# Graph attention in split float32: row scaling behind the value products, projections of the next batch inside the turn

## The diff under test

The row scaling of the probabilities is gone. The unscaled exponentials are transposed and multiplied, and the factors of four heads, repeated over 32 columns each, are transposed (R) and multiplied onto the 128 x 256 sum of those heads on VectorE (OV), after which ScalarE and GpSimd split it into hi and lo (H). The values' hi and lo parts stand side by side in one stationary operand, so a head takes four value matmuls; the lo products land on partitions 64 to 127 of another half of the bank, are copied down by ScalarE and added by VectorE. The products of two heads share 64 partitions. The bias matmuls have 128-row operands, zero but for two rows. A batch's input transpose and its query and key projections (stage N) and the scores of its first two heads are made in the turn before its attention. Steps go by one head where they went by two, the graph layers' score product is cut into three chunks with two buffers, and adjacency is loaded a second time for its transpose. Each step waits by a table for the last user of its bank.

```diff
-    VAL = [0, 128, 224, 352]
-    SLOT = [VAL[j] - HD * j for j in range(PER)]
-    VW = VAL[-1] + HD
+    VW = 7 * HD
+    HEAD_AT = 3 * HD
...
-        pt_lo = qk_part[:, 1, :, :]
-
+        xt_hi = sb("xt_hi", [P, HC, N], F32R)
+        xt_lo = sb("xt_lo", [P, HC, N], F32R)
...
-        v_hi = sb("v_hi", [P, NT, HC, VW], F32R)
-        v_lo = sb("v_lo", [P, NT, HC, VW], F32R)
+        bias_row = sb("bias_row", [P, H], F32R)
+        bias_of = sb("bias_of", [P, len(BIAS)], F32R)
+        v_both = sb("v_both", [P, NT, PAIRS, VW], F32R)
+        heads_lo = sb("heads_lo", [P, N])
+        heads = sb("heads", [P, N])
+        factors_out = heads_lo
...
-        C_STEPS = {"zc", "affine", "residual", "store"}
+        STAGE = {"N": 0, "A": 1, "B": 2, "C": 3}
+        STAGE_OF = {"XT": "N", "QK": "N", "V": "A", "S": "A", "N": "A", "R": "A", "T": "A", "PV": "A", "OV": "A", "H": "A", "O": "A",
+                    "LN": "A", "adj": "A", "keep": "B", "AT": "B", "ht": "B", "m": "B", "lin": "B", "u": "B", "e": "B",
+                    "ctx": "B", "z": "B", "zc": "C", "affine": "C", "residual": "C", "store": "C"}
+        AHEAD = {("S", 0), ("S", 1)}
         ORDERS = {
             "sp": [
-                ("XT",), ("QK", 0), ("QK", 1), ("QK", 2), ("store",), ("V",), ("AT",),
+                ("AT",), ("QK", 0), ("XT",), ("store",), ("QK", 1), ("adj",), ("V",), ("QK", 2),
             ],
             "pe": [
-                ("XT",), ("QK", 0), ("QK", 1), ("ht", 0), ("QK", 2), ("m", 0, 0), ("S", 0), ("m", 0, 1),
-                ("m", 0, 2), ("S", 1), ("V",), ("u", 0), ("S", 2), ("lin", 0), ("T", 0), ("ctx", 0), ("T", 1),
-                ("PV", 0), ("S", 3), ("ht", 1), ("PV", 1), ("T", 2), ("S", 4), ("m", 1, 0), ("lin", 1), ("T", 3),
-                ("S", 5), ("PV", 2), ("m", 1, 1), ("m", 1, 2), ("PV", 3), ("T", 4), ("u", 1), ("PV", 4), ("T", 5),
-                ("PV", 5), ("O",), ("ctx", 1), ("AT",),
+                ("V",), ("T", 0), ("S", 2), ("T", 1), ("S", 3), ("PV", 0), ("ht", 0), ("S", 4), ("AT",),
+                ("m", 0, 0), ("S", 5), ("m", 0, 1), ("T", 2), ("XT",), ("lin", 0), ("T", 3), ("PV", 1), ("S", 6),
+                ("PV", 2), ("QK", 0), ("m", 0, 2), ("PV", 3), ("R", 0), ("u", 0, 0), ("S", 7), ("T", 4), ("T", 5),
+                ("u", 0, 1), ("S", 8), ("u", 0, 2), ("T", 6), ("PV", 4), ("T", 7), ("PV", 5), ("ctx", 0), ("PV", 6),
+                ("T", 8), ("S", 9), ("PV", 7), ("S", 10), ("ht", 1), ("QK", 1), ("S", 11), ("R", 1), ("m", 1, 0),
+                ("m", 1, 1), ("lin", 1), ("m", 1, 2), ("S", 0), ("u", 1, 0), ("T", 9), ("T", 10), ("PV", 8),
+                ("u", 1, 1), ("u", 1, 2), ("PV", 9), ("PV", 10), ("T", 11), ("S", 1), ("QK", 2), ("PV", 11),
+                ("R", 2), ("ctx", 1), ("O",),
             ],
             "act": [
-                ("XT",), ("QK", 0), ("zc",), ("QK", 1), ("ht", 0), ("QK", 2), ("m", 0, 0), ("m", 0, 1),
-                ("m", 0, 2), ("S", 0), ("S", 1), ("V",), ("u", 0), ("e", 0), ("lin", 0), ("T", 0), ("S", 2),
-                ("z", 0), ("T", 1), ("ht", 1), ("S", 3), ("T", 2), ("PV", 1), ("m", 1, 0), ("S", 4), ("lin", 1),
-                ("T", 3), ("S", 5), ("m", 1, 1), ("m", 1, 2), ("PV", 3), ("T", 4), ("T", 5), ("u", 1), ("PV", 5),
-                ("e", 1), ("AT",),
+                ("V",), ("T", 0), ("zc",), ("T", 1), ("ht", 0), ("AT",), ("S", 2), ("m", 0, 0), ("S", 3), ("XT",),
+                ("S", 4), ("m", 0, 1), ("T", 2), ("S", 5), ("lin", 0), ("T", 3), ("S", 6), ("QK", 0), ("OV", 0),
+                ("m", 0, 2), ("T", 4), ("T", 5), ("S", 7), ("u", 0), ("e", 0), ("T", 6), ("S", 8), ("H", 0),
+                ("T", 7), ("z", 0), ("T", 8), ("ht", 1), ("QK", 1), ("OV", 1), ("S", 9), ("m", 1, 0), ("m", 1, 1),
+                ("S", 10), ("S", 11), ("lin", 1), ("m", 1, 2), ("H", 1), ("T", 9), ("T", 10), ("u", 1), ("T", 11),
+                ("e", 1), ("QK", 2), ("OV", 2), ("H", 2), ("S", 0), ("S", 1),
             ],
             "dve": [
-                ("XT",), ("zc",), ("QK", 0), ("QK", 1), ("ht", 0), ("residual",), ("S", 0), ("m", 0, 0), ("S", 1),
-                ("m", 0, 1), ("m", 0, 2), ("QK", 2), ("store",), ("N", 0), ("u", 0), ("V",), ("N", 1), ("e", 0),
-                ("lin", 0), ("S", 2), ("ctx", 0), ("T", 0), ("z", 0), ("N", 2), ("T", 1), ("S", 3), ("ht", 1),
-                ("S", 4), ("N", 3), ("PV", 1), ("T", 2), ("m", 1, 0), ("S", 5), ("lin", 1), ("T", 3), ("N", 4),
-                ("m", 1, 1), ("m", 1, 2), ("PV", 3), ("T", 4), ("N", 5), ("u", 1), ("T", 5), ("PV", 5), ("e", 1),
-                ("O",), ("ctx", 1), ("LN",),
+                ("zc",), ("V",), ("T", 0), ("S", 2), ("ht", 0), ("S", 3), ("T", 1), ("S", 4), ("S", 5), ("m", 0, 0),
+                ("residual",), ("XT",), ("T", 2), ("store",), ("S", 6), ("m", 0, 1), ("lin", 0), ("N", 0), ("T", 3),
+                ("QK", 0), ("OV", 0), ("m", 0, 2), ("S", 7), ("T", 4), ("u", 0), ("T", 5), ("S", 8), ("e", 0),
+                ("N", 1), ("ctx", 0), ("T", 6), ("z", 0), ("T", 7), ("S", 9), ("S", 10), ("T", 8), ("ht", 1),
+                ("QK", 1), ("m", 1, 0), ("m", 1, 1), ("S", 11), ("OV", 1), ("lin", 1), ("m", 1, 2), ("T", 9),
+                ("T", 10), ("u", 1), ("N", 2), ("T", 11), ("S", 0), ("e", 1), ("QK", 2), ("OV", 2), ("S", 1),
+                ("ctx", 1), ("O",), ("LN",),
             ],
             "pool": [
...
+            o = 2 * HD * lo
+            return v_both[:, n, :, o:o + 5 * HD].rearrange("p g (j w) -> p g j w", w=HD)[:, :, 0:5:4, :]
+
+        def v_src(n):
+            return bank[bank_of(f"V{n}")][:, 0:H].rearrange("p (g j w) -> p g j w", g=PAIRS, w=HD)
+
+        def v_pair(kt, g, i):
+
+            return v_both[:, kt, g, HEAD_AT * i:HEAD_AT * i + P]
...
             def bias(o, n, start):
-                return pe.matmul(o, stack[SR:SR + 2, 1, 0, 0:P],
-                                 stack[SR:SR + 2, 0, 2 * n:2 * n + 2, :].rearrange("p a b -> p (a b)")[:, 0:H],
-                                 start=start, stop=False)
+                return pe.matmul(o, bias_of[:, n:n + 1].to_broadcast([P, P]), bias_row[:, :], start=start, stop=False)
...
+                    if name == "T":
+                        h, = arg
+                        pe.wait_ge(s_exp, at(t, 2 * HEADS, 2 * h + 2))
+                        bank_free(pe, f"P{h}", k, fixed)
+                        for kt in range(NT):
...
-                    if name == "T":
-                        g, = arg
-                        for i in range(2):
-                            h = 2 * g + i
-                            pe.wait_ge(s_norm, at(ta, HEADS, h + 1))
...
-                            mm.then_inc(pt_full, 1)
+                                mm = pe.transpose(bank[bank_of(f"P{h}")][:, kt * N + n * P:kt * N + (n + 1) * P],
+                                                  prob[:, h // 2 % 2, h % 2, n, kt * P:(kt + 1) * P], ident[:, :])
...
                     if name == "PV":
-                        g, = arg
-                        c = g // 2
-                        if g % 2 == 0:
-                            if c > 0:
-                                pe.wait_ge(ot_lo, at(ta, HC, c))
-                            else:
-                                pe.wait_ge(qk_lo, at(ta, HC, HC))
-                        for i in range(2):
-                            j = 2 * (g % 2) + i
-                            sl = slice(SLOT[j], SLOT[j] + P)
-                            pe.wait_ge(pt_hi_s, at(ta, HEADS, 2 * g + i + 1))
-                            for kt in range(NT):
-                                rh = pt_hi[:, 2 * i + kt, :]
-                                pe.matmul(ov_bank[:, 0:N], v_hi[:, kt, c, sl], rh, start=j == 0 and kt == 0, stop=False)
-                                pe.matmul(ov_bank[:, 0:N], v_lo[:, kt, c, sl], rh, start=False, stop=False)
-                            pe.wait_ge(pt_lo_s, at(ta, HEADS, 2 * g + i + 1))
-                            for kt in range(NT):
-                                mm = pe.matmul(ov_bank[:, 0:N], v_hi[:, kt, c, sl], pt_lo[:, 2 * i + kt, :],
-                                               start=False, stop=j == PER - 1 and kt == NT - 1)
+                        h, = arg
+                        g, i = h // 2, h % 2
+                        if h == 0:
+                            pe.wait_ge(v_lo_s, at(t, NT, NT))
+                        if h % PER == 0:
+                            bank_free(pe, f"H{h // PER}", k, fixed)
+                        o = ov_bank[:, g % 2 * N:(g % 2 + 1) * N]
+                        pe.wait_ge(pt_hi_s, at(t, HEADS, h + 1))
+                        for kt in range(NT):
+                            pe.matmul(o, v_pair(kt, g, i), pt_hi[:, 2 * i + kt, :], start=i == 0 and kt == 0, stop=False)
+                        pe.wait_ge(pt_lo_s, at(t, HEADS, h + 1))
+                        for kt in range(NT):
+                            mm = pe.matmul(o, v_pair(kt, g, i), pt_lo[:, 2 * i + kt, :], start=False,
```

(162 more changed lines are left out.)

569 lines of the change are left out of this document (274 added, 295 removed).

## The program it belongs to

```python
def attention(x, adj):                       # 12 heads of 32
    q, k = heads(x @ Wq.T), heads(x @ Wk.T)
    v = heads(x @ Wv.T + bv)
    scores = q @ k.T * 384 ** -0.5 + 2 * adj
    scores = where(any(scores != 0, -1), scores, -inf)
    p = nan_to_num(softmax(scores))
    return merge(p @ v) @ Wo.T + bo

def gat(h, adj):                             # two layers, weights of their own
    for l in range(2):
        u = where(upper_or_diag, h @ (h @ Wl.T).T, h @ (h @ Wr.T).T) / sqrt(384)
        e = exp(u) * adj
        h = relu(norm(e / (sum(e) + 1e-10) @ (h @ Wlin.T + b_lin)) * a + b)
    return h

x = layernorm(x + attention(x, adj))
x = layernorm(x + gat(x, adj))
```

## Where the time went without the edit

| | |
|---|---|
| median of three runs | 2389.09 us (2387.3 to 2391.14) |
| the profiled execution's own time, and its span | 2390.98 us, 2389.3 us |
| TensorE matmuls busy | 2227.3 us, 93%, 15,030 matmuls |
| TensorE weight loads busy | 2064.0 us, 86% |
| VectorE busy | 1698.1 us, 71%, 5,479 instructions |
| ScalarE busy | 1473.6 us, 62%, 4,831 instructions |
| GpSimd busy | 397.7 us, 17% |
| mean granted TensorE clock | 0.975 of full speed |
| the chain of waits that ended last | TensorE 84%, VectorE 8%, issue 3%, ScalarE 2% |
| ScalarE copy of two transposed heads, 128 x 512 | 593 ns each |

### Profiler output for the unedited kernel

One profiled execution on the slowest core, in us unless ns is written; L12 is line 12 of the kernel. 1 busy time (PEld: TensorE's weight loads), 2 busy tenths in 40 slices (PEclk: granted clock), 3 DMA queues, 4 the chain that ended last, 5 costly groups with the idle time before them and its releaser, 6 DMA issues.

```text
span 2389.3 us, 51109 instructions
## 1 busy us (share of the span) xinstructions
PE 2227.3 (93%) x15030; PEld 2064.0 (86%) x15030; DVE 1698.1 (71%) x5479; ACT 1473.6 (62%) x4831; POOL 397.7 (17%) x620
## 2 busy tenths in 40 slices
PE   5899999999999999999999999999999999999985
PEld 5788888988888988888988888988888988888985
DVE  4577777777777777777777777777777777777673
ACT  4566755666755666755666755666755666755562
POOL 0010121110121110121110121110121110121111
PEclk8899999999999999999999999999999999999998
DMA  5112222112222111222111222111222112222110
GB/s 164 45 38 48 64 64 57 43 43 49 64 64 57 43 44 47 64 64 57 42 45 47 64 64 57 44 42 48 64 64 57 43 43 48 64 64 57 34 31 14
DMA packets 132681, 128.43 MB, mean 54 GB/s; under 512 B 22052, under 2 KB 132648, under 8 KB 132648
## 3 DMA queue, kind: packets, MB, share of 16 engines
q1 hardware_dynamic: 132648, 128.03, 21.6%
HBM read 39.86 MB, written 12.58 MB: 22 GB/s over the span
## 4 chain that ended last, share of the span: by engine, by line
PE 84%; DVE 8%; issue 3%; ACT 2%; SPq 1%; DMA 1%; POOL 0%; DVEq 0%; POOLq 0%; ACTq 0%
PE bank L428 10%; PE bank L443 9%; PE bank L438 8%; PE bank L439 8%; PE bank L430 8%; PE bank L429 8%; PE bank L540 6%; PE bank L561 5%; PE bank L557 4%; PE bank L558 4%; PE bank L447 4%; PE bank L525 4%; PE bank L600 2%; DVE stat_b L998 1%; PE bank L651 1%
## 5 line engine op out<-in xcount | busy, mean ns | idle before, releaser
L724 ACT ACTIVATE prob<-prob,nmax 128x256 f32<-128x256 f32 x768 | 382.5, 504 | 0.0
L735 ACT ACTIVATE qk_part<-bank 128x512 fp32r<-128x512 f32 x384 | 207.9, 593 | 225.2 <-PE bank L540 137.2
L719 ACT ACTIVATE junk<-prob 128x256 bf16<-128x256 f32 x768 | 312.1, 414 | 1.3 <-DVE nmax L897 1.3
L1082 POOL TENSOR_TENSOR ex<-ex,adjT 128x256 f32<-128x256 f32 x128 | 91.6, 738 | 1323.0 <-ACT ex L797 1323.0
L897 DVE CUSTOM_DVE_ANT_0 prob<-bank,adj_in 128x256 f32<-128x256 f32 x768 | 279.1, 420 | 44.3 <-PE bank L525 31.7
L920 DVE TENSOR_TENSOR qk_part<-bank,qk_part 128x512 fp32r<-128x512 f32 x384 | 245.4, 680 | 84.5 <-ACT qk_part L735 84.2
L438 PE MATMUL bank<-h_hi,w_hi 128*128 128x256 f32 x1152 | 290.4, 281 | 1.8 <-ACT h_hi L775 1.4
L439 PE MATMUL bank<-h_hi,w_lo 128*128 128x256 f32 x1152 | 289.9, 281 | 0.0
L540 PE MATMUL bank<-ident,prob 128*128 128x128 f32 x1536 | 214.8, 283 | 70.2 <-DVE qk_part L920 69.9
L698 ACT ACTIVATE qk_part<-bank 128x512 fp32r<-128x512 f32 x96 | 57.4, 598 | 332.4 <-DMA stack<-qk_part 228.0
L540 PEld LDWEIGHTS bank<-ident,prob 128*128 128x128 f32 x1536 | 180.2, 145 | 87.4 <-issue 84.0
(11 more groups left out here) (136 smaller groups left out, 5889.5 us busy)
## 6 DMA issues: line engine op xcount, KB each, us to landing
stack<-qk_part SPq DMA_DIRECT2D x1152, 64.0 KB, 2.0
xin<-in_x_dram SPq DMA_DIRECT2D x32, 384.0 KB, 3.9
x<-in_x_dram SPq DMA_DIRECT2D x32, 384.0 KB, 3.1
out_dram<-cz SPq DMA_DIRECT2D x32, 384.0 KB, 2.4
adj_in<-in_adj_dram SPq DMA_DIRECT2D x32, 256.0 KB, 2.7
prob<-in_L_gnn_Wq_dram SPq DMA_DIRECT2D x3, 192.0 KB, 2.6
prob<-in_L_gnn_Wk_dram SPq DMA_DIRECT2D x3, 192.0 KB, 3.9
prob<-in_L_gnn_Wv_dram SPq DMA_DIRECT2D x3, 192.0 KB, 4.5
```

The source lines that it names most:

```text
L719: act.activation(junk[:, n, :], prob[:, g % 2, h % 2, n, :], ACT.Abs, accum_out=asum[:, h, n:n + 1]).then_inc(s_abs, 1)
L724: act.activation(p, p, ACT.Exp, bias=nmax[:, h, n:n + 1], scale=-1.0, accum_out=esum[:, h, n:n + 1]).then_inc(s_exp, 1)
```

## On the chip

The edit saved 6.5% of the run time.

| | before | after |
|---|---|---|
| median | 2389.86 us | 2234.90 us (2231.83 to 2237.21, four runs) |
| ratio, with 95% interval | | 0.9352 (0.9336 to 0.9368) |
| TensorE busy, matmuls | 2227.3 us, 15,030 | 2053.9 us, 14,454 |
| VectorE, ScalarE, GpSimd busy | 71%, 62%, 17% | 71%, 71%, 20% |
| steady turn, mean of 25 | 71.71 us | 66.36 us |

The account below looks back on a forecast made before the run. TensorE, busy 93%, was taken as the bound: -200 (value products) - 25 (bias) + 27 (new transposes) = -198 us, and 35 us of waits back; 2389 - 198 - 35 = 2156, taken as 2150 us, 8 in 10 between 2085 and 2210.

Parts of the forecast that it names:

- TensorE as the bound: Whole kernel: TensorE sets the time, busy 2227.3 of 2389.3 us (93%), against VectorE 71% and ScalarE 62%.
- The price of a value matmul: Value products on TensorE: six matmuls a head become four, 768 fewer at 260 ns each, 200 us less.
- The bias: 256 bias matmuls on TensorE: 438 ns each with 2-row operands, 340 ns with 128-row ones, 25 us less.
- The waits: TensorE ahead of the probability transposes: about half of 69.9 us of waiting comes back, 35 us.
- The new transposes: Row factors on TensorE: six transposes a batch added, 192 at 140 ns, 27 us more.
- The ends: Filling and draining the pipeline: stay about as they are.
- The way to a slower kernel: Chain behind every four heads, exposed whole: about 3.5 us, three times in 32 turns, 336 us back, about 2520 us; slower 0.04.

## Afterwards

### Why the prediction was right in its direction and wrong in its size

The kernel became 155 us faster (2389.86 to 2234.90 us, ratio 0.9352, 0.9336 to 0.9368), because TensorE, which bounds every turn, has less to do. A turn is one round of the software pipeline, 32 batches in all. Two parts of the change carry it: value matmuls that are fewer, and bias matmuls that no longer have two rows. With the 768 lo-value matmuls alone left out, the kernel before took 2322.33 us, 67.7 us less than the 2390.05 us measured beside it. With the two-row bias alone put back, the changed kernel took 2317.37 us, 82.5 us more. The two were measured in different kernels and need not add exactly, but their sum of 150 us leaves little of the 155 us to the rest. The finer steps and the projections moved into the turn before were not measured alone; that they bring little is a difference, not a run.

- **TensorE as the bound** was forecast and was right. With the row scaling alone left out, the kernel before took 2387.41 us (0.9994, 0.9984 to 1.0004), though VectorE lost 209 us of work.
- **The price of a value matmul is the step that failed.** The prediction divided each line's busy time by its count, got 260 ns, and took 200 us for 768 of them; they were worth 68 to 76 us. Lines whose matmuls alternate overlap in time, and each line's busy time counts the overlap in full, so the three busy times cannot be added. In the timeline the next 256-column matmul starts 0.12 us after the one before, and the value products' share fell by 2.39 us a full-clock turn, 76 us in 32 turns. Left out alone the 768 matmuls brought 67.7 us: their share fell by 2.46 us a turn, idle rose by 0.46 us in exchange, and fewer turns had a fall of the clock (9 of 25 against 14). The Trainium skill says in "Perfetto Trace Analysis", section "Identifying the Most-Contended Engine", that TensorE's busy share is not a good measure of how close a kernel is to roofline, because matmuls are pipelined. The trace agrees on the pipelining, 0.28 us a record and 0.12 us of spacing, and the price of one matmul made from busy time fails by it too.
- **The bias was priced too low.** The prediction compared record with record, 438 against 340 ns, 25 us in all. The cost is in the neighbours as well: a two-row matmul starts 268 ns after a 384-column one where 174 is usual, and the next starts 367 ns later (medians of the kernel before). Measured it was 82.5 us, 322 ns each. In "TensorEngine Tiling (Array Packing)", section "Key Properties", the Trainium skill says that a change of tiling mode drains TensorE. Slow starts on either side of the two-row matmuls fit that, but no run here shows which mode a matmul used, so the drain as the reason stays open; the 96-row score matmuls show no such gap (a full 256-column matmul is followed by one after 117 ns). The zeros that fill the rows are shown to remove the cost, the mechanism is not.
- **The waits: 35 us were expected back, and steady idle rose** from 3.10 to 3.37 us a turn. The prediction named finer steps, filler and the scaling, gone from between exp and transpose, for it. But the wait was never made by the scaling: with the scaling left out of the kernel before, 65.1 of its 69.9 us stayed. It is for a lo part that VectorE makes behind the graph layer's statistics, before and after alike. It did not go away by reordering either: with one lo part ahead of the statistics it moved to the next head (2251.59 us), with both ahead it moved to the next layer's input (2344.01 us), and with a projection of the next batch put into that wait it was cut from 115.9 to 51.7 us but followed by another (2329.60 us).
- **The new transposes** were put at 27 us. Their own spacing is 0.41 us a turn, 13 us; the matmul behind each of the three pairs in a turn holds the next one back by 83 ns more than usual, an estimated 8 us on top. That term was too high by some 6 us.
- **The ends and the clock.** The ends were taken as equal and the clock was left out. Span less 31 mean turns is 166 us before and 178 after, 12 us more. Falls of the clock lengthen the mean turn by 0.84 us before (71.71 against 70.87) and by 0.37 us after, 15 us less over 31 turns.
- **The way to a slower kernel**, an exposed chain behind every four heads, did not happen: waits for the summed or split heads are 3.0, 1.5 and 0.2 us in the whole run.
- **Two errors of opposite sign** made the miss look smaller than it was. The forecast of 2150 us was 85 us below the measured time, while the value term alone was over by 124 to 132 us and the bias term under by 57 us. With the bias priced right and the rest as it stood, the forecast would have been 57 us further off.

In turns: 4.88 us less in a full-clock turn and 0.47 us fewer by the clock make 5.35 us, times 31 is 166 us, and less 12 us for the ends it is 154 us of the 155. This divides the span and so closes by its making; what shows the causes are the runs with one part left out or put back.

### What to carry to other kernels

Price a matmul by the distance from its start to the next start in a timeline, its neighbours' included, and not by busy time over count; where kinds alternate, the sums of several lines count the same time more than once. Look at the neighbours of an odd-shaped matmul before taking it for cheap: that eight bias matmuls a turn had two rows cost 82.5 us, and 24 value matmuls a turn cost 67.7 us. A wait whose two sides both hang on long chains is moved, not removed, by exchanging two steps, so follow both chains to the next thing that needs them before counting on it.

### What the runs showed of the hardware that was not expected

- The clock falls behind waits of a few microseconds, and what it takes comes on top of them. In the kernel before, a wait of 1.90 us that ended at 1063.09 us is followed by matmuls that start 0.21 us apart, where 0.12 us is the full-clock spacing. Three stretches of that kernel: start and end, length, busy time of TensorE's matmuls, its weight loads, VectorE, ScalarE and GpSimd, then the granted clock (third from the right), the DMA share and GB/s:

```profile
1055.00:1063.00 8.00, 5.89 (x33) 4.86 (x31) 7.07 (x25) 5.31 (x19) 1.20 (x2) 1.00 0.36 98
1064.00:1067.00 3.00, 3.00 (x16) 3.00 (x15) 1.75 (x8) 1.27 (x3) 0.00 (x0) 0.50 0.40 131
1068.00:1075.00 7.00, 7.00 (x54) 6.63 (x53) 5.38 (x23) 6.94 (x24) 0.00 (x0) 1.00 0.00 0
```

  It went from 2.4 to 1.2 GHz and back. A steady turn with such a fall took 72.3 us, one without 70.9 us, with the same work. The wait alone does not decide it: it is in every steady turn and the fall in 14 of 25, and with the lo-value matmuls left out the same wait of 1.90 us went with a fall in 9 of 25.
- The same idle time in one piece did worse than in two. In full-clock turns idle was 3.37 us with waits of 1.57 and 0.56 us and 3.47 us with one of 2.22 us, and the time 2234.90 and 2251.59 us; the mean granted clock was 0.978 and 0.967. With a wait of 3.45 us it was 0.950. Where between these a fall becomes frequent was not tried.
- A matmul of 2 rows disturbs those on either side of it, one of 96 rows does not: 367 against 120 ns to the next start (384 and 256 columns, where 174 and 118 are usual).
- A group of transposes seems to end cheaply and does not. From a transpose to the next it is 109 ns, from the last one to a matmul 28 ns (medians of the changed kernel), but that matmul is followed after 202 ns where 119 is usual: 28 + 202 is no less than 109 + 119. That the same 48 transposes in smaller groups took 4.67 us a turn where they had taken 5.42 saved little by itself: value products, transposes of probabilities and scores together fell by 2.90 us a turn, and 24 fewer matmuls at 119 ns are 2.86. The changed kernel, around a pair of the new transposes:

```profile
1009.51 0.39 PE L620 MATMUL bank<-ident,heads_lo 128*128 128x128 f32 x2
1009.65 0.36 PE L510 MATMUL bank<-h_hi,w_hi 128*128 128x256 f32 x1
1009.86 0.28 PE L511 MATMUL bank<-h_hi,w_lo 128*128 128x256 f32 x1
1009.98 0.28 PE L510 MATMUL bank<-h_hi,w_hi 128*128 128x256 f32 x1
```
